# Placing batches 4 to 7 inside attention's first batch, low halves in three turns, one mask product per head

**Profiler page.** One profiled execution on the slowest core, in us unless ns is written; L12 is line 12 of the kernel. 1 busy time (PEld: TensorE's weight loads), 2 busy tenths in 40 slices (PEclk: granted clock), 3 DMA queues, 4 the chain that ended last, 5 costly groups with the idle time before them and its releaser, 6 DMA issues. The chain is left out here.

```text
span 910.4 us, 16161 instructions
## 1 busy us (share of the span) xinstructions
PE 625.7 (69%) x5046; PEld 565.3 (62%) x5046; DVE 537.1 (59%) x1786; ACT 344.3 (38%) x1137; POOL 358.6 (39%) x431
## 2 busy tenths in 40 slices
PE   5200000256788788788774699799999799999994
PEld 4200000135676666666653598789898799999994
DVE  6288869896676876776763145355445444444542
ACT  4200000015677767767651133233333233333331
POOL 6810000066530550540311448674857722326431
PEclk9755555587899999999985699999999899999998
DMA  5921110009200010110100739939579932212221
GB/s 145 53 51 31 26 27 2 12 0 326 91 13 2 25 48 1 36 37 12 43 31 29 203 106 300 297 74 264 169 168 288 277 60 35 35 23 58 47 31 15
DMA packets 63931, 79.49 MB, mean 87 GB/s; under 512 B 22976, under 2 KB 52480, under 8 KB 63744
## 3 DMA queue, kind: packets, MB, share of 16 engines
q0 software_dynamic: 28160, 60.72, 24.5%
q1 hardware_dynamic: 30848, 16.45, 8.9%
q10 hardware_dynamic: 4864, 1.60, 0.7%
HBM read 62.41 MB, written 15.30 MB: 85 GB/s over the span
## 5 line engine op out<-in xcount | busy, mean ns | idle before, releaser
L1107 PE MATMUL bank<-KZ,wsplit 128*128 128x256 f32 x1920 | 249.5, 283 | 17.8 <-POOL wsplit L595 16.3
L1107 PEld LDWEIGHTS bank<-KZ,wsplit 128*128 128x128 f32 x1920 | 237.9, 193 | 19.5 <-issue 19.5
L1515 DVE SCALAR_TENSOR_TENSOR bank<-bank,b2T,X 128x256 f32<-128x256 f32 x160 | 78.8, 493 | 185.3 <-ACT X L868 185.3
L868 ACT ACTIVATE X<-bank,b1T 128x256 f32<-128x256 f32 x160 | 75.9, 474 | 249.8 <-PE bank L1107 247.9
L1122 PE MATMUL bank<-wsplit,QT 128*128 128x256 f32 x960 | 138.8, 284 | 8.8 <-DVE QT L1500 8.8
L1122 PEld LDWEIGHTS bank<-wsplit,QT 128*128 128x128 f32 x960 | 121.5, 188 | 17.4 <-DVE QT L1500 10.3
L913 PE MATMUL bank<-CE,rowin 8*120 8x15 f32 x2 | 0.6, 366 | 139.4 <-DVE align L1220 139.4
L1043 PE MATMUL bank<-ident,attention 128*128 128x128 f32 x384 | 67.6, 286 | 41.5 <-DVE attention L1445 21.3
L913 PEld LDWEIGHTS bank<-CE,rowin 8*120 8x120 f32 x2 | 0.5, 292 | 139.6 <-DVE align L1220 139.6
L595 POOL TENSOR_TENSOR wsplit<-raw,wsplit 128x1024 fp32r<-128x1024 f32 x34 | 80.3, 2381 | 10.4 <-DMA wsplit<-in_W 6.8
L1030 PE MATMUL bank<-KZ,QT 128*128 128x128 f32 (+1 forms) x256 | 80.7, 341 | 4.7 <-ACT KZ L785 4.7
(11 more groups left out here) (231 smaller groups left out, 1151.7 us busy)
## 6 DMA issues: line engine op xcount, KB each, us to landing
raw<-in_W POOLq DMA_DIRECT2D x24, 1024.0 KB, 6.5
wsplit<-in_W POOLq DMA_DIRECT2D x24, 1024.0 KB, 9.6
X<-expert_rows SPq DMA_DIRECT2D x21, 256.0 KB, 2.7
expert_rows<-padrow SPq DMA_DIRECT2D x8, 260.0 KB, 2.4
X<-in_x SPq DMA_DIRECT2D x8, 256.0 KB, 4.7
out<-X SPq DMA_DIRECT2D x8, 256.0 KB, 2.1
align<-cum_cost SPq DMA_DIRECT2D x15, 72.0 KB
cum_cost<-align ACTq DMA_DIRECT2D x64, 8.0 KB
```

The lines of the kernel that those rows point to most:

```text
L868: act.activation(silu[:, f % 2, :], HB[f % 3][:, 0, :], ACT.Silu, bias=b1T[:, e, f:f + 1]).then_inc(s_silu, 1)
L1107: last = pe.matmul(HB[f % 3][:, j, :], w[:, c, o], x[:, c, :], start=(c == 0 and k == 0), stop=(c == 1 and k == 2))
L1515: dve.scalar_tensor_tensor(HB[f % 3][:, 0, :], HB[f % 3][:, 1, :], b2T[:, e, f:f + 1], silu[:, f % 2, :], ALU.add, ALU.mult).then_inc(s_hb, 1)
```

**Old kernel.**

| | before |
|---|---|
| median of three runs (lowest, highest) | 910.75 us (904.78, 913.08) |
| the profiled execution, its span | 912.1 us, 910.4 us |
| busy: PE, DVE, ACT, POOL | 625.7, 537.1, 344.3, 358.6 us |
| path's last products, then first placement on VectorE | 176.84, 177.11 us |
| first scores of attention | 215.04 us |
| first weights of the experts fetched, low halves made | 204.43, 215.09 to 231.86 us |
| addition of the first batch's attention to X on GpSimd | 265.02 us |

**Computes.**

```python
x = x + xattn(ctx, layernorm(x))      # per batch (8): x 256x256, ctx 120x256
x = x + ffn(layernorm(x))
# xattn: distances of ctx rows to layernormed rows, time-warping cost table,
#        backtracked path (i, j); expanded[j] += ctx[i] along the path
# ffn:   h = x + attention(rms_norm(x, n1)); h + moe(rms_norm(h, n2))
# attention: rope, then 16 heads of 16 in 4 groups of keys and values, causal:
scores = einsum('bghsd,bgtd->bghst', Q, K) / sqrt(16.)
attn = softmax(scores + triu(-1e9, k=1))
# moe: 8 experts, the best 2 per row; per expert
h = (x @ W2 + b2) * silu(x @ W1 + b1)          # 256 -> 1024
out += weight * (h @ W3 + b3)                  # 1024 -> 256
```

**Change tried.** Batches 4 to 7 are no longer placed before attention. VectorE makes their matrices behind heads 3, 6, 9 and 11 of the first batch, TensorE multiplies them at heads 5, 7, 10 and 12 into the shared banks (`late`), and VectorE adds them to X and takes statistics at heads 6, 8, 11 and 13 (`add_late`); the joint aggregates follow at head 14 and the scales at heads 0 and 2 of the second batch. GpSimd fetches the first expert's weights when those scales are there, and makes one third of the low halves at the end of each of its turns 1, 2 and 3. A head's two mask products become one, with the mask's tile read twice, and the wider half of the scores is multiplied first.

```diff
+        PLACED = {3: 4, 6: 5, 9: 6, 11: 7}
+        AT_PLACED = {5: 4, 7: 5, 10: 6, 12: 7}
+        ADDED = {6: 4, 8: 5, 11: 6, 13: 7}
...
-        EARLY = 6
+        EARLY = 4
...
# GpSimd
-            def low(e):
+            def low(e, part=(0, 1, 2)):
...
-                for k in range(2 if e else 3):
+                for k in part[0:2] if e else part:
...
-                if b == 0:
-                    pool.wait_ge(s_x1, 2 * B)
+                if b == 1:
+                    pool.wait_ge(s_r2, len(JOINT))
                     pool.wait_ge(s_bT, 1)
                     fetch(0)
                     fetch(1)
                     high(0)
-                    low(0)
...
+                if 1 <= b <= 3:
+                    low(0, (b - 1,))
# ScalarE
-                if name == "qkv1":
-                    deviations(2)
...
+                    if b == 0 and h == 15:
+                        deviations(2)
+                    if b == 1 and h == 1:
+                        scales(2)
# TensorE
+            def late(b):
+                m = slot("xp", b)
+                pe.wait_ge(s_pm, b + 1)
+                for u in range(2):
+                    last = pe.matmul(m[:, u, :], Pm[:, b, u * P:(u + 1) * P], C[:, b, :], start=True, stop=True)
+                last.then_inc(s_mp, 1)
...
-                for u in range(2):
+                for u in (1, 0):
                     n = P * (u + 1)
                     pe.matmul(f[:, u * P:u * P + n], QT[:, q, h // 2, u * P:(u + 1) * P],
-                              KZ[:, 2 * q + h % 2, grp, 0:n], start=True, stop=False)
-                    last = pe.matmul(f[:, 2 * u * P:(2 * u + 1) * P], identr[:, :], maskr[:, :], start=False, stop=True)
-                last.then_inc(s_sc, 1)
+                              KZ[:, 2 * q + h % 2, grp, 0:n], start=(u == 1), stop=False)
+                pe.matmul(f.rearrange("p (k s) -> p k s", k=4)[:, 0:3:2, :], identr[:, :],
+                          maskr[:, :].unsqueeze(1).to_broadcast([P, 2, P]), start=False, stop=True).then_inc(s_sc, 1)
...
-                if name == "qkv1":
-                    for b in range(EARLY, B):
-                        placed(b)
# VectorE
+            def add_late(b):
+                k = number["xp", b]
+                dve.wait_ge(s_mp, k + 1)
+                dve.tensor_tensor(X[:, 2 * b:2 * b + 2, :], X[:, 2 * b:2 * b + 2, :], M[k % 2][:, :, :], ALU.add).then_inc(s_mf[k % 2], 1)
+                read_out(dve, "xp", b)
+                for u in range(2 * b, 2 * b + 2):
+                    last = dve.bn_stats(st[:, u, :], X[:, u, :])
+                link(last)
...
             norms(0)
-            place(6)
-            place(7)
             for name in PREP:
                 prep(name, 0)
-                if name == "qkv1":
-                    add_x(6)
-                    add_x(7)
-                    spread(2)
-                    mean_square(2)
-                    row_scale(2)
...
+                    if b == 0 and h in PLACED:
+                        place(PLACED[h])
+                    if b == 0 and h in ADDED:
+                        add_late(ADDED[h])
+                    if b == 0 and h == 14:
+                        spread(2)
+                    if b == 1 and h == 0:
+                        mean_square(2)
+                    if b == 1 and h == 2:
+                        row_scale(2)
```

More of the change, by code:

```diff
@@ L370, in xattn_moe_kernel @@
                     number[AT_PREP[h], b + 1] = len(number)
+                if b == 0 and h in AT_PLACED:
+                    number["xp", AT_PLACED[h]] = len(number)
                 if h in AT_POST and b >= 1 and (AT_POST[h] != "rk" or b - 1 in ROUTED):
@@ L736, in deviations, with scales @@
                 act.activation(rs[:, lo:hi], sd[:, lo:hi], ACT.Exp, scale=-0.5).then_inc(s_sq2, 1)
+            def scales(k):
+                lo, hi = 2 * JOINT[k][0], 2 * JOINT[k][1]
                 act.wait_ge(s_st2, 2 * k + 2)
@@ L742, in _ @@
             deviations(0)
+            scales(0)
             deviations(1)
+            scales(1)
             act.wait_ge(s_w, 16 * NW)
@@ L831, in _ @@
                 prep(name, 0)
-                if name == "qkv1":
-                    deviations(2)
-            act.wait_ge(s_x1, 2 * B)
+            act.wait_ge(s_x1, 2 * EARLY)
             act.dma_start(b3b[:, :, :], A["b3"].partition_broadcast(P)).then_inc(s_b, 16)
@@ L1039, in turn @@
                 else:
-                    pe.wait_ge(s_x1, 2 * B)
+                    pe.wait_ge(s_x1, 2 * EARLY)
                 f = flat(PTp[g % 2])
@@ L1079, in _ @@
                         prep(AT_PREP[h], b + 1)
+                    if b == 0 and h in AT_PLACED:
+                        late(AT_PLACED[h])
                     if h in AT_POST and b >= 1 and (AT_POST[h], b - 1) in number:
@@ L1250, in add_x @@
                     dve.tensor_tensor(X[:, 2 * b + u, :], X[:, 2 * b + u, :], XP[b % 2][:, u, :], ALU.add).then_inc(s_x1, 1)
+            def add_late(b):
[6 more added lines that the diff above has]
+                link(last)
             def spread(k):
                 lo, hi = 2 * JOINT[k][0], 2 * JOINT[k][1]
[L1254 to L1257, removed]
+                if k < 2:
+                    dve.wait_ge(s_x1, hi)
+                    for u in range(lo, hi):
+                        last = dve.bn_stats(st[:, u, :], X[:, u, :])
+                    link(last)
                 for u in range(lo, hi):
@@ L1284, in _ @@
             spread(1)
-            place(4)
-            place(5)
             mean_square(1)
-            add_x(4)
             row_scale(1)
-            add_x(5)
             dve.wait_ge(s_w, 16 * NW)
```

**After the run.** New time over old: 1.0102, so slower.

| | before | changed |
|---|---|---|
| median (lowest, highest) | 910.86 us (904.78, 913.08) | 919.18 us (916.21, 920.53) |
| ratio to before, 95% interval | | 1.0102 (1.0060, 1.0144) |
| the profiled execution, its span | 912.1 us, 910.4 us | 916.21 us, 914.5 us |

The ratios compare fast executions alone, those of the experiments with executions of the kernel before that ran beside them (medians 907.90 and 907.85 us); of the ten executions with the low halves moved two were slow, and the other eight have a median of 905.93 us.

What follows compares the result with a forecast made beforehand. Up to attention's first head it saw a chain through one engine at a time, VectorE above all; the first batch would leave VectorE nearly full. Terms -10 + 3 + 1 - 5 = -11 us gave 900 us, range 891 to 907.

Steps and rivals of the forecast that it cites:

- ahead of attention: Up to attention's first head: lifting out batches 4 to 7 brings that head 10 us earlier (6.5, 2.7 and about 1).
- in its first batch: Attention's first batch: TensorE's order ties placements to heads, costing 3 us; VectorE busy about 30 of 34 us.
- the low halves in three later batches: Three later batches of attention: GpSimd making the first expert's low halves there costs 1 us.
- the mask product: Each head's scores: one mask product less saves 4 to 5 us, of 14 us over 128 heads if all were saved.
- the strongest way to the other side: First batch: VectorE bounds, TensorE's clock falls, batch grows 18 us; mask product worth nothing; 919 us. Slower by over 1%: 0.06.

**Why the prediction was wrong.**

It forecast 900 us (891 to 907) and got 919.18: the wrong side, outside the range. The sum was -10 ahead of attention, +3 in its first batch, +1 for the low halves in three later batches and -5 for the mask product.

**The main cause of the slowdown**, mis-sized as 1 us: the low halves of the first expert's weights, which GpSimd now makes in three later batches, one third in each. GpSimd starts a pair of subtractions, 4.83 us, right behind its addition of a batch's attention, and that is when VectorE multiplies the same batch's new rows by the norm's weights. Those two instructions took 4.74 to 4.76 us in each of the three batches and 0.88 before; TensorE stood 2.6 us for them, and its granted clock behind that was 0.50, the lower of its two levels (1.2 GHz), for some 6 us. From one batch's addition to the next the three stretches grew from 31.49, 34.38 and 31.50 us to 35.92, 39.40 and 35.82: 13.8 us, of which 11.6 are the added length of the two multiplications; that the lower clock made the rest is not shown apart. With the subtractions moved behind GpSimd's next rotation of rows, nothing else changed, the two instructions took 0.90 us and the kernel 907.34, ratio to before 0.9969 (0.9934, 1.0004) where the changed kernel has 1.0102. I had given no working for the 1 us. I had taken the slow copy of the keys beside the subtractions (1.96 us for 0.29) as a cost that the move would end, and did not look up which instruction of VectorE would run beside them in the new place.

The Trainium skill, "SBUF — State Buffer", section "Who interferes with whom", states that a VectorE instruction with two inputs in SBUF contends with a GpSimd instruction that reads SBUF, and its section "Summary: rules for kernel authors" that the second one to issue is fully blocked until the first finishes. This case's trace agrees for subtractions: two multiplications beside two of them took 4.76 us, about 2.4 each, as long as one subtraction. It differs for GpSimd's instruction with one tensor input: beside the rotation's scaling of X the two multiplications took 0.90 us, 0.88 in the kernel before, and there the measurement decides.

**The mask product**, one in place of two per head, forecast at -5, was worth nothing that the times show: alone in the kernel before it gave 908.16 us beside 907.90, ratio 1.0003 (0.9976, 1.0031), and with two products put back the changed kernel took 918.96 us, ratio 1.0117 for 1.0102. In an undisturbed batch TensorE did gain 0.05 to 0.06 us at a head's transposes, and waited the same time longer for their evacuation (1.57 became 1.62, 0.57 became 0.63). I saw that it waited there and still counted a third of the saving.

**Ahead of attention**, where lifting out the placement of four batches was to bring the first head 10 us forward, the mechanism was right and the term 1.75 us too large: from the path's last products to the first scores took 30.96 us in place of 39.21. More than that difference shows in the clock: the first projections took 4.87 us at a granted clock of 0.58, before 2.82 at 1.00.

```profile
188.60:193.60 5.00, 4.87 (x8) 2.47 (x8) 1.01 (x5) 0.90 (x4) 4.71 (x6) 0.58 0.00 0
```

That is the changed kernel's line of busy time by engine (PE, PEld, DVE, ACT, POOL), granted clock and DMA. Of the kernel before, the same projections:

```profile
196.70:199.60 2.90, 2.85 (x9) 1.82 (x10) 2.79 (x5) 0.88 (x3) 2.74 (x5) 1.00 0.00 0
```

The lower clock is not tied to the later placement: in the kernel before with one mask product alone the same projections took 5.38 us at 0.52, and the whole stretch 41.73; against that the first scores come 10.8 us earlier.

**In the first batch** the placements cost no more than was forecast: 51.24 us from the first scores to the first addition of attention, 49.21 before, +2.0 for +3. Even that is not all theirs: the kernel with the subtractions moved is the same up to there and took 48.80 us, at a granted clock of 0.92 in place of 0.89. VectorE, forecast to be busy about 30 of 34 us, was busy 27.75. So the strongest way to the other side that I named, a first batch grown by 18 us, did not happen, and neither did its fall of the clock (0.88 there for 0.83 before); yet its time, 919 us, is the one that was measured, by another way.

**Not forecast**: the stretch from the fourth to the fifth batch's addition, 34.36 us before and 37.13 changed, with no low halves in it. In 8 us of it the granted clock was 0.57 against 1.00 before, first the changed kernel, then the one before:

```profile
383.90:391.90 8.00, 7.20 (x39) 5.19 (x40) 2.07 (x7) 4.55 (x19) 6.15 (x7) 0.57 0.30 106
```

```profile
383.20:391.20 8.00, 7.41 (x59) 5.37 (x57) 5.24 (x17) 6.67 (x26) 5.45 (x6) 1.00 0.32 111
```

It grew as much with two mask products per head (37.26) and with one mask product alone in the kernel before (36.71), where the second stretch grew too, from 34.38 to 36.79, and it did not with the low halves moved (34.30), left out (34.31) or made in one go (34.30). Each of these is a single profiled execution. What decides it stays open; it is 2.8 us of the profiled execution.

Altogether: -8.25 and +2.03, so 6.2 us gained by the later placement in the profiles, which no whole kernel's time shows clear of noise (0.9969, with an interval up to 1.0004, is the best); +13.8 for the low halves, +2.8 for the fourth stretch, -1.0 for the rest: +9.3 in the profiles from the same point on, +8.3 by the medians.

**What to carry to other kernels.**

When work of GpSimd is moved beside other work of VectorE, name the instructions of VectorE that will run in that very microsecond, above all those whose operands lie in SBUF on the path that others wait for; the place in the turn was worth some 12 us here for the same subtractions. An instruction taken from an engine that then waits for another engine is no gain: read from the chain of waits whether its next wait only grows by what was saved. And compare stretches from a point up to which both kernels are alike, as that point itself lay at 170.26 to 175.83 us in the seven profiles.

**What was not expected of the hardware.**

Two subtractions back to back did not let VectorE's two multiplications through together: two of 0.44 us took 4.76, so each waited out one subtraction, while with 1.22 us between two pairs of subtractions, when all were made in one go, both passed in 0.88. With the subtractions moved behind the rotation a product of only 32 columns was held for 2.28 us, 0.19 elsewhere, just as well as one of 256, so in these runs the cost is set by GpSimd's instruction and not by the size of VectorE's. VectorE's reads from PSUM kept their times: in the kernel before, the row maxima at 230.03 us took 0.28 and 0.41 us in the midst of a pair of subtractions, as elsewhere.
